# Experts: the down-projection with gated rows stationary, and the last 32 rows of four experts in four column groups

**Trace summary.** The page is one execution under the profiler, slowest core; times in us unless marked ns, Lnnn a source line. Parts: engine busy times, 40 slices in busy tenths (PEclk is TensorE's granted clock), DMA queues, the critical chain, the costliest instruction groups (busy, mean ns, idle before and its releaser), DMA issues. The chain is left out here.

```text
span 1396.4 us, 27742 instructions
## 1 busy us (share of the span) xinstructions
PE 1257.5 (90%) x9549; PEld 1115.4 (80%) x9550; DVE 616.1 (44%) x1485; ACT 418.8 (30%) x801; POOL 484.2 (35%) x698
## 2 busy tenths in 40 slices
PE   1878869999799985999779999999999999999995
PEld 1444436777677754999779999999999999999995
DVE  4676656775466675989512122122122122122121
ACT  1455652111333423767311121121121121121120
POOL 4234202221101141333225445444444444444433
PEclk9998987999999987999889999999999999999998
DMA  7411100001756534011147888887887887888871
GB/s 206 177 41 26 37 20 20 0 0 52 185 145 149 117 77 147 27 35 45 29 146 246 265 268 247 272 267 244 265 265 248 269 268 247 262 266 250 270 231 19
DMA packets 101567, 221.70 MB, mean 159 GB/s; under 512 B 16258, under 2 KB 65402, under 8 KB 101115
## 3 DMA queue, kind: packets, MB, share of 16 engines
q1 hardware_dynamic: 77626, 192.01, 43.0%
q0 software_dynamic: 19712, 24.79, 8.7%
q10 hardware_dynamic: 4160, 4.00, 1.0%
HBM read 197.75 MB, written 24.12 MB: 159 GB/s over the span
## 5 line engine op out<-in xcount | busy, mean ns | idle before, releaser
L2163 PE MATMUL ps<-xt,wring 128*128 128x160 f32 x3072 | 440.5, 300 | 0.7 <-ACT xt L2105 0.7
L2163 PEld LDWEIGHTS ps<-xt,wring 128*128 128x128 f32 x3072 | 424.8, 191 | 1.2 <-ACT xt L2105 1.1
L2072 DVE TENSOR_TENSOR gt<-ps,sil 128x480 f32<-128x480 f32 x128 | 84.2, 658 | 523.1 <-ACT sil L2112 523.1
L2173 PE MATMUL ps<-gt,wring 128*128 128x160 f32 x1536 | 219.1, 299 | 0.0
L2173 PEld LDWEIGHTS ps<-gt,wring 128*128 128x128 f32 x1536 | 212.1, 190 | 0.0
L2037 POOL DMA_INDIRECT out<-za,to_a x64 | 102.3, 1598 | 290.2 <-DVE zb L2083 288.2
L2112 ACT ACTIVATE sil<-ps 128x480 f32<-128x480 f32 x128 | 73.1, 571 | 366.2 <-PE ps L2163 366.2
L408 DVE TENSOR_REDUCE qpad<-ps 128x2 f32<-128x512 f32 x128 | 83.1, 688 | 45.0 <-PE ps L561 43.8
L2039 POOL DMA_INDIRECT out<-zb,to_b x64 | 85.3, 1333 | 19.5 <-issue 19.5
L2007 POOL DMA_INDIRECT xa<-table,rows_a x61 | 62.8, 1030 | 52.3 <-POOL rows_a L2004 36.2
L485 ACT ACTIVATE pt<-ps,bm 128x1024 f32<-128x1024 f32 x64 | 67.8, 1111 | 43.3 <-PE ps L575 43.3
(11 more groups left out here) (253 smaller groups left out, 2062.3 us busy)
## 6 DMA issues: line engine op xcount, KB each, us to landing
wring<-in_experts SPq DMA_DIRECT2D x256, 576.0 KB, 4.5
ks<-k_dram SPq DMA_DIRECT2D x24, 256.0 KB
qs<-q_dram SPq DMA_DIRECT2D x24, 256.0 KB
k_dram<-kparts SPq DMA_DIRECT2D x8, 512.0 KB, 2.9
q_dram<-qparts SPq DMA_DIRECT2D x8, 512.0 KB, 3.3
ctx_t<-in_ctx_t ACTq DMA_DIRECT2D x6, 512.0 KB, 3.9
wring<-in_shared SPq DMA_DIRECT2D x1, 2304.0 KB
x_state<-in_x SPq DMA_DIRECT2D x1, 2048.0 KB, 9.3
```

The lines of the kernel that those rows point to most:

```text
L2072: dve.tensor_tensor(gt[:, s % 2, h * HF:(h + 1) * HF, :], ps[:, UP + 2 * h + 1, 0:HF * CAP].rearrange("p (f c) -> p f c", c=CAP), sil[:, h ...
L2163: ins = pe.matmul(ps[:, UP + 2 * h + n, f * CAP:(f + 1) * CAP], w1[s][:, d, c:c + P], xt[:, x, d, :], start=(d == 0), stop=(d == 1))
L2173: ins = pe.matmul(ps[:, DOWN, d * CAP:(d + 1) * CAP], w2[s][:, f, d * P:(d + 1) * P], gt[:, s % 2, f, :], start=(f == 0), stop=(f == KF - 1))
```

**Old kernel.**

- runs of the kernel before: 1393.49, 1398.35, 1398.19 us; median 1398.19
- profiled execution: 1398.17 us, span of the trace 1396.4 us, mean granted clock 0.964
- busy in the span: PE 1257.5 us (90%), PEld 1115.4, DVE 616.1, ACT 418.8, POOL 484.2
- `up`, L2163: 3072 records, 440.5 us busy
- `down`, L2173: 1536 records, 219.1 us busy
- `turn_back`, L2182 and L2183: 128 records each, 31.5 and 31.4 us
- weights of the experts: 256 pieces of 576 KB on SP's queue

**Reference program.**

```
idx, w   = top 8 of 64 gates per token, w normalised
buf[e]   = rows of the tokens that chose expert e, at most 160 (CAPACITY), 256 wide
h        = buf[e] @ w1[e].T               # 256 -> 1536
x1, x2   = halves of h
out[e]   = (x1 * silu(x2)) @ w2[e].T      # 768 -> 256
y[token] += w * out[e][slot of the token]
```

**Modification.**

`down` now holds 128 gated rows stationary and streams the down weights (256 columns), so that its output has rows as partitions; `turn_back` and ScalarE's copy `keep_zt` are gone. The output alternates between two banks. The last 32 rows of an expert are kept apart (`gr`, eight places), and once in four experts `rests` multiplies those of four experts in four column groups of TensorE into one bank, where DVE scales them with one instruction. The last four experts are done as two, one and one. For this the down weights stay longer: they have eight places (`w2x` beside `wring`), and are loaded by a piece of their own that waits for the `rests` of two quartets before; the up weights come in two pieces that wait for `up` of the expert four before. The adds are five steps behind instead of two, in the last steps two a step; `za` has eight places. DVE's product is two instructions (128 rows and 32 rows of each block), and its loop is unrolled. To make room, two buffers of the second attention lie in unused columns of the weight ring, and the split shared weights are released before `experts`.

```diff
         @block.sync
-                sp.wait_ge(down_ready, e - RING + 1)
+                sp.wait_ge(up_ready, 2 * (e - RING) + 2)
                 apart(sp)
-                for c in range(PARTS):
-                    if 1 <= c <= 2:
-                        sp.wait_ge(up_ready, 2 * (e - RING + 2) + c)
...
+                for c in range(2):
+                    n = slice(c * W1 // 2, (c + 1) * W1 // 2)
...
+                if not known(e, TURNS):
+                    sp.wait_ge(rest_ready, 2 * i + s // RING - 1)
+                    apart(sp)
+                sp.dma_start(w2_at[s], a["experts"][ds(e, 1), :, W1:WCOLS].rearrange("o p n -> p (o n)")
+                             ).then_inc(g.w_loaded[r], 16)
         @block.gpsimd
                 pool.wait_ge(z_ready, e + 1)
                 apart(pool)
-                if not (isinstance(e, int) and e == 0):
+                pool.wait_ge(zq_ready, q + 1 if groups is None else groups)
+                apart(pool)
+                if not known(e, 1):
                     pool.wait_ge(added, 32 * e)
...
-                if not (isinstance(e, int) and e < 2):
-                    add(e - 2, (s - 2) % RING)
...
+                if known(e, RING + 1):
+                    return
+                if isinstance(e, int) and e > LAST:
+                    late = e - LAST - 1
+                    for n in (LAST - RING + 2 * late, LAST - RING + 2 * late + 1):
+                        add(n, n // TURNS, n % TURNS, None if n < LAST else E1 // RING)
+                else:
+                    add(e - RING - 1, i - (s < RING + 1), (s - RING - 1) % TURNS)
         @block.vector
+                dve.tensor_tensor(gt[:, s % 2, f, :], up[:, :, 0:P], sil[:, h, :, 0:P], ALU.mult)
+                dve.tensor_tensor(gr[:, s, f, :], up[:, :, P:CAP], sil[:, h, :, P:CAP], ALU.mult).then_inc(gt_ready, 1)
...
+            def scale_rests(q, p, count, first=0, upto=RING):
+
+                dve.wait_ge(rest_ready, count + 1)
+                dve.wait_ge(weights_kept, RING * q + upto)
+                if not known(q, 2):
+                    dve.wait_ge(added, 32 * RING * (q - 1))
+                n = slice(CAPX * first, CAPX * upto)
+                dve.tensor_scalar(zq[n, p, :], ps[n, REST, 0:D], wq[n, p:p + 1], None, ALU.mult).then_inc(zq_ready, 1)
         @block.tensor
             def down(e, s):
                 pe.wait_ge(gt_ready, 2 * e + 2)
...
-                for d in range(2):
-                    for f in range(KF):
-                        ins = pe.matmul(ps[:, DOWN, d * CAP:(d + 1) * CAP], w2[s][:, f, d * P:(d + 1) * P],
-                                        gt[:, s % 2, f, :], start=(f == 0), stop=(f == KF - 1))
+                for f in range(KF):
+                    ins = pe.matmul(ps[:, DOWN[s % 2], 0:D], gt[:, s % 2, f, :], w2[s][:, f, :],
+                                    start=(f == 0), stop=(f == KF - 1))
                 ins.then_inc(down_ready, 1)
...
+            def rests(count, s, first=0, upto=RING):
+
+                if not known(count, 1):
+                    pe.wait_ge(zq_ready, count)
+                for f in range(KF):
+                    for j in range(first, upto):
+                        ins = pe.matmul(ps[CAPX * j:CAPX * (j + 1), REST, 0:D], gr[:, s + j, f, :], w2[s + j][:, f, :],
+                                        start=(f == 0), stop=(f == KF - 1), tile_position=(0, CAPX * j))
+                ins.then_inc(rest_ready, 1)
...
             def body(e, i, s):
-                up(e, 2 * i + s // RING, s % RING, s, 0)
-                if not (isinstance(e, int) and e < 2):
-                    turn_back(e - 2, (s - 2) % RING)
+                up(e, i, s, 0)
                 if not (isinstance(e, int) and e == E1 - 1):
...
+                up(e, i, s, 1)
+                if not known(e, 1):
+                    down(e - 1, (s - 1) % TURNS)
+                if s % RING == 0 and not known(e, RING):
+                    rests(2 * i + s // RING - 1, (s - RING) % TURNS)
+                if isinstance(e, int) and e == E1 - 2:
+                    rests(E1 // RING - 1, RING, 0, 2)
+                if isinstance(e, int) and e == E1 - 1:
+                    rests(E1 // RING, RING, 2, 3)
...
+            steps(pe, E1, body, TURNS)
+            down(E1 - 1, TURNS - 1)
+            rests(E1 // RING + 1, RING, 3, 4)
```

More of the change, by code:

```diff
@@ L1950, in experts @@
         W1 = 2 * 2 * FF
+        W2 = KF * D
         HF = KF // 2
+        TURNS = 2 * RING
         w1 = [g.wring[:, s, 0:W1].rearrange("p (k f) -> p k f", k=2) for s in range(RING)]
-        w2 = [g.wring[:, s, W1:WCOLS].rearrange("p (k d) -> p k d", k=KF) for s in range(RING)]
+        w2x = sb("w2x", [P, RING, W2])
+        w2_at = [g.wring[:, s, W1:WCOLS] for s in range(RING)] + [w2x[:, s, :] for s in range(RING)]
+        w2 = [w.rearrange("p (k d) -> p k d", k=KF) for w in w2_at]
         rows_a, rows_b, xa, xb = g.rows_a, g.rows_b, g.xa, g.xb
@@ L1971, in experts, with known @@
         ps = g.ps
-        UP, DOWN, BACK, TURN = 0, 4, 5, 6
+        UP, DOWN, REST, TURN = 0, (4, 7), 5, 6
+        LAST = E1 - RING
         block = ctx.enter_context(nc.Block())
+        def known(e, below):
+            return isinstance(e, int) and e < below
         @block.sync
@@ L1977, in load @@
             def load(e, i, s):
-                if isinstance(e, int) and e < RING:
+                r = s % RING
+                if known(e, RING):
                     if e == 2:
@@ L1997, in gather @@
             def gather(e, s, q):
-                if not (isinstance(e, int) and e < RING):
+                if not known(e, RING):
                     pool.wait_ge(turned, e - RING + 1)
@@ L2021, in gather_rests, with add @@
                                         bass.IndirectOffsetOnAxis(ap=rows_b[:, p:p + 1], axis=0)).then_inc(rest_gathered[p], 16)
-            def add(e, s):
-                if not (isinstance(e, int) and e < 2):
+            def add(e, i, s, groups=None):
+                r, p, q = s % RING, s // RING, 2 * i + s // RING
+                if not known(e, 2):
                     pool.wait_ge(added, 32 * (e - 1))
@@ L2057, in _, with keep_weights @@
         def _(dve):
[L2058 to L2062, removed]
+            def keep_weights(e, i, s):
+                r, p = s % RING, s // RING
+                dve.wait_ge(gathered[r], 16 * (2 * i + p + 1))
+                if r == 0:
+                    dve.wait_ge(rest_gathered[p], 16 * (i + 1))
+                    if not known(e, TURNS):
+                        dve.wait_ge(zq_ready, 2 * i + p - 1)
+                if not known(e, RING):
@@ L2076, in scale @@
             def scale(e, s):
-                dve.wait_ge(z_turned, e + 1)
+                dve.wait_ge(down_ready, e + 1)
                 dve.wait_ge(weights_kept, e + 1)
[L2080 to L2083, removed]
@@ L2085, in body @@
-            def body(e, i, s):
[L2086 to L2094, removed]
+                if not known(e, TURNS):
+                    dve.wait_ge(added, 32 * (e - TURNS + 1))
@@ new lines, in body @@
+            def body(e, i, s):
+                keep_weights(e, i, s)
+                hidden(e, i, s, 0)
+                if not known(e, 2):
+                    scale(e - 2, (s - 2) % TURNS)
+                if s % RING == 1 and not known(e, RING):
+                    q = 2 * i + s // RING - 1
+                    scale_rests(q, (s // RING - 1) % 2, q)
+                if isinstance(e, int) and e == E1 - 1:
+                    scale_rests(E1 // RING - 1, 1, E1 // RING - 1, 0, 2)
+                hidden(e, i, s, 1)
@@ L2096, in _ @@
+            for e in range(E1):
+                body(e, e // TURNS, e % TURNS)
+            scale(E1 - 2, TURNS - 2)
+            scale_rests(E1 // RING - 1, 1, E1 // RING, 2, 3)
+            scale(E1 - 1, TURNS - 1)
+            scale_rests(E1 // RING - 1, 1, E1 // RING + 1, 3, 4)
         @block.scalar
@@ L2100, in keep_xt @@
                 if s % RING == 0:
-                    if not (isinstance(e, int) and e < 2 * RING):
+                    if not known(e, TURNS):
                         act.wait_ge(up_ready, 2 * (e - RING))
@@ L2113, in silu @@
                                ).then_inc(sil_ready, 1)
[L2115 to L2120, removed]
             keep_xt(0, 0)
@@ L2126, in body @@
                 if not (isinstance(e, int) and e == E1 - 1):
-                    keep_xt(e + 1, (s + 1) % (2 * RING))
+                    keep_xt(e + 1, (s + 1) % TURNS)
                 silu(e, 1)
[L2129 to L2133, removed]
+            steps(act, E1, body, TURNS)
         @block.tensor
@@ L2168, in down @@
                 pe.wait_ge(gt_ready, 2 * e + 2)
-                if not (isinstance(e, int) and e == 0):
-                    pe.wait_ge(zt_ready, e)
-                for d in range(2):
-                    for f in range(KF):
-                        ins = pe.matmul(ps[:, DOWN, d * CAP:(d + 1) * CAP], w2[s][:, f, d * P:(d + 1) * P],
```

(14 more changed lines are left out.)

119 lines of the change are left out of this document (58 added, 61 removed).

**After the run.** Faster: a run takes 1.0% less time than it did.

The changed kernel takes 1380.32 us, the median of seven runs (1378.97 to 1389.43), against 1396.96 us, the median of seven of the kernel before; the ratio is 0.9895, with a 95% interval of 0.9866 to 0.9923. The forecast was 1381.5 us and "faster". The profiled execution took 1379.89 us, its span is 1378.1 us.

A forecast was written before the change was run, and what follows sets the result against it. TensorE's instruction time was taken to bound the expert stage; -21.2 us up to step 63 and +4.5 us of tail gave -16.7 us against 1398.17 us: 1381.5 us, own range 1377 to 1387, wider range 1374 to 1392.

The forecast's parts named there:

- TensorE's time sets the stage: In the stage of the 64 experts, time is TensorE's instruction time: four experts in 40.5 us instead of 41.97.
- `down` and `turn_back`: Per expert on TensorE: `down` falls to 2.59 us, saving 0.67 us, and dropping `turn_back` saves 0.44 us.
- `rests`: New TensorE work once per four experts: six rounds at 0.4425 us plus 0.29 us of switching, 2.945 us a visit.
- the extra transposes: On TensorE, an extra pair of transposes for the shared rest rows, 0.25 us in four experts.
- rivals 1 and 2: Slower `rests` rounds: 1, less overlap, 0.572 us, 1394 us, chance 0.09; 2, groups hinder each other, 0.764 us, 1412 us, 0.08.
- no overlap: Upper bound of a `rests` round if its column groups do not overlap at all: 1.73 us; whole kernel 1505 us.
- Up to T(63): T(63), the start of step 63's first half of `up`, comes 21.2 us earlier.
- The tail: From step 63's start to the end: 34.4 us, 4.5 more than before, set by the queue of adds, not TensorE.
- Add 56: Expert 56's add is issued 6.5 us after step 61 starts; seven more follow at 5.49 us each.
- a sign of being wrong: At the kernel's end: the forecast is wrong if the last eight adds come faster than 5.5 us apart.
- Rival 3: Adds pace the whole expert stage, from a landing of 7.5 us; about 1440 us at 8.5 us; chance 0.03.

The follow-up runs named there:

- the last experiment: The one-round kernel with `down` doing two of its six blocks, loads, adds and waits unchanged: 1300.98 us.
- the one-round kernel: The changed kernel with `rests` doing one of its six rounds, all else the same: 1344.20 us.

**Why the prediction was right.**

**TensorE's time sets the stage.** Shown from both sides: 26.2 us put back cost 26.2 us, 34.7 us taken out gave 34.5 us.

**`down` and `turn_back`.** The forecast 2.59 us is what L2207 takes, and 0.44 us is what four transposes cost when they come back.

**`rests`.** 2.945 us a visit was the forecast. Measured: 40.47 less four times 9.33 less the 0.22 of the extra transposes is 2.93 us. The row of L1366 was the right one to take, the mean of L589 and the row groups of L575 (rivals 1 and 2) were not: one group's 12 records and four groups' 48 take the same time, 3.97 times the work. The Trainium skill ("TensorE: Matmul & The Clock Gate", section "Measured speedup vs the span model") has 3.07 times for four row tiles and 2.38 times for three column tiles; the trace's 3.97 times for four column groups doesn't agree with so low a gain, and the trace decides here. That the four streams read far-apart places cost nothing. The price that I gave to no overlap, 1.73 us a round, wasn't reached even with the groups in turn (7.98 / 6 = 1.33).

**Up to T(63).** Forecast 21.2 us, measured 21.5.

**The tail.** Forecast 34.4 us from T(63), measured 35.0. Add 56 was issued at T(61) + 6.50, as forecast; seven cycles took 39.3 us instead of 38.4, since one of them was 6.4 us. I had named adds less than 5.5 us apart as a sign of being wrong: three of the seven cycles are 5.37 to 5.45 us, but their mean is 5.61, and the queue of adds sets the end as forecast. That the queue of adds sets the end and not TensorE is shown by scaling the rests first.

**What is left.** 21.5 - 5.1 = 16.4 us; the spans differ by 18.3. The 1.9 us lie ahead of the stage (it begins at 713.43 and 711.58), where the code is the same but for the places of two buffers. In the seven runs of the experiments this point lay between 705.5 and 718.1 us with one and the same code ahead of it (709.4 to 716.8 in the four on one chip), so a difference of 1.9 us is within the spread between runs. That the median came out 1.2 us from the forecast is then partly luck; the 16.4 us are not. One slip in the chances: rivals 2 and 3 alone add up to 0.11, and I gave 0.10 to all that is slower.

**Where a reason was wrong.** Rival 3, the adds as the pace of the whole stage, I called far off because gathers land in 4.9 us. The step that failed is that comparison: an add's transfers beside the loads land after 7.0 us (second one, median) and 8.3 us (first), not near 4.9. The formula, landing plus 2.64 us, takes the second one: 9.6 us, and the rival was to take over at a landing of 7.5, so it was 0.5 us away. Measured cycles are 9.8 to 10.2 us (adds at 1004.54, 1014.74, 1024.54 and 1034.30), held by TensorE's steps once in each quartet, where GpSimd waits some 3 us for its data (36.5 us in 12 waits between 800 and 1280 us). The low chance came out right, but by 3 to 4.1 us in four experts (these 3 us, or 40.5 against the 36.4 of the last experiment), not by half. The range and the forecast didn't hang on it.

**What to carry to other kernels.**

When a few columns of a matmul's stationary operand are left over, collect those of several independent pieces and send them to different column groups, and order the stream so that neighbours go to different groups; take the price from a row with the same shape and group positions, not from a mean over a line. When the busiest engine gets shorter, ask of each serial chain that runs beside it (here an add that waits for the landing of the one before) how long a cycle is under this load; its waits on data, summed per round, are the headroom that is left. And where such a chain ends the kernel, the time from its first release to the end is the number to cut, often by moving one small instruction ahead of another.

**What the runs showed of the hardware that I had not expected.**

- Six fp32 matmuls of 128x32 against 256 columns in one column group take 2.71 us, 24 of them over four groups 2.73 us. In turn, one group after the other, 24 take 7.98 us; at each change of group the next one runs some 0.86 us ahead.
- The first transfer of an indirect add lands after 3.7 to 3.9 us at the end, where 27 GB/s are moved in all, and after 8.3 us (median) beside 260 to 270 GB/s; the second after 2.8 and 7.0 us. The gathers on the same queue have medians of 4.9 us before and 5.0 after, and of 4.3 to 5.9 in the experiments.
- An add's landing isn't a constant to plan with: with steps a little longer and the same loads, the first transfer's median is 4.4 us where it was 8.3, but the second's is 6.4 where it was 7.0, and the add is over only with that. Pressed harder the chain didn't get slower: four adds in 36.4 us at some 300 GB/s, where the one-round kernel, in which GpSimd hardly waited for data, has four experts in 38.3.
- A wait of TensorE can cost more than its length: in the run with the short `down`, after a wait of 4.5 us, the granted clock is 0.50 from 900 to 904 us, and half an `up` takes 5.70 us there, where it takes 3.43 at the full clock.
